# A decoder layer with eight experts: weight columns read ahead of the first tile, TensorE's loop written out

### What is the reference?

```python
x = x + attn(layernorm(x))             # 64 sequences x 64 tokens, 128 wide, 16 heads
x = x + xattn(layernorm(x), ctx, ctx)
x = x + ffn(layernorm(x))

def ffn(x):
    x = x + msa(layernorm(x, ln1_w, ln1_b))
    xf = layernorm(x, ln2_w, ln2_b)
    one_hot = one_hot_of(argmax(xf @ gate_w + gate_b))         # 8 experts
    h = gelu(einsum('td,edh->teh', xf, w1))                    # 128 -> 512
    y = einsum('teh,ehd->ted', h, w2)                          # 512 -> 128
    return x + einsum('te,ted->td', one_hot, y)
```

### What does the change do?

The registers for all 39 columns are filled in three reads of 13 columns each, after the table's semaphore and before the semaphore of the weights' second half. TensorE's steps no longer use the loop helper: 41 steps are written out. Each step's operations and waits stay as they were, with constants where the loop had the loop variable. The other engines' programs are unchanged.

```diff
@@ -1026,13 +1026,7 @@
-            columns = {}
-
             def expert_step(s, least, r, turn, at, run):
-                if at == 0:
-
-                    ks = [k for k in range(-2, run - 1) if behind(s, least, -k, SLOT_TILES) is not None]
-                    columns.update(zip(ks, weight_columns(s + ks[0], len(ks))))
                 j = behind(s, least, 0, SLOT_TILES)
...
-                    col = columns[at - 1]
+                    col = columns[j]
...
-                    col = columns[at - 2]
+                    col = columns[j]
...
             pe.wait_ge(tables, 1)
+            columns = [c for first in range(0, SLOT_TILES, 13) for c in weight_columns(first, min(13, SLOT_TILES - first))]
             pe.wait_ge(w_lo, 2)
-            expert_pipeline(pe, expert_step, 2)
+            for s in range(SLOT_TILES + 2):
+                expert_step(s, s, s % RING, s // RING, 0, 0)
```

### Where does the old version spend its time?

One profiled execution on the slowest core, in us unless ns is written; L12 is line 12 of the kernel. 1 busy time (PEld: TensorE's weight loads), 2 busy tenths in 40 slices (PEclk: granted clock), 3 DMA queues, 4 the chain that ended last, 5 costly groups with the idle time before them and its releaser, 6 DMA issues.

```text
span 654.3 us, 27659 instructions
## 1 busy us (share of the span) xinstructions
PE 521.0 (80%) x11284; PEld 371.5 (57%) x11285; DVE 415.1 (63%) x1144; ACT 270.3 (41%) x482; POOL 184.4 (28%) x273
## 2 busy tenths in 40 slices
PE   2489999999999999999999999994741077677760
PEld 1245666666666677666776777763641066565650
DVE  5557777777566666667665666546657255566662
ACT  1033343343344444444565665645410044444440
POOL 4511121121112122121111111002487623444450
PEclk9999999999999999999999999998655577787795
DMA  9801111111122222221111111100011111111119
GB/s 284 293 31 39 51 60 36 48 56 38 52 70 81 76 77 72 72 73 59 61 59 60 60 60 60 61 25 1 22 36 44 32 44 45 45 45 48 48 40 256
DMA packets 56168, 44.58 MB, mean 68 GB/s; under 512 B 6704, under 2 KB 53552, under 8 KB 55840
## 3 DMA queue, kind: packets, MB, share of 16 engines
q1 hardware_dynamic: 53536, 34.66, 17.7%
q0 software_dynamic: 2272, 4.67, 2.1%
q10 hardware_dynamic: 288, 4.19, 1.5%
HBM read 14.64 MB, written 16.28 MB: 47 GB/s over the span
## 4 chain that ended last, share of the span: by engine, by line
PE 58%; issue 10%; DVE 9%; POOL 8%; DMA 8%; SPq 4%; ACT 3%; POOLq 0%; DVEq 0%; ACTq 0%
PE psum L842 18%; PE psum L905 8%; POOL slots L395 6%; PE psum L891 6%; PE psum L962 5%; DMA apart<-qkT 5%; PE psum L849 5%; DVE mrow L567 3%; PE psum L970 3%; SPq L303 2%; PE psum L1067 2%; PE psum L954 2%; PE psum L922 2%; PE psum L1052 1%; PE psum L931 1%
## 5 line engine op out<-in xcount | busy, mean ns | idle before, releaser
L567 DVE TENSOR_REDUCE mrow<-psum 128x16 bf16<-128x1024 f32 x96 | 117.4, 1223 | 111.4 <-PE psum L842 110.9
L430 ACT ACTIVATE probT<-psum 128x1024 f32<-128x1024 f32 x96 | 98.3, 1024 | 104.7 <-PE psum L891 104.7
L842 PE MATMUL psum<-apart,qkT 32*64 32x256 f32 x3072 | 135.3, 403 | 6.5 <-DMA apart<-qkT 2.5
L891 PEld LDWEIGHTS psum<-own,mrow 64*64 64x64 bf16 x3072 | 55.9, 107 | 37.3 <-issue 37.3
L364 POOL TENSOR_TENSOR veps<-mom,eps 128x2 f32<-128x2 f32 x48 | 9.7, 203 | 218.2 <-DVE mom L598 218.2
L842 PEld LDWEIGHTS psum<-apart,qkT 32*64 32x64 f32 x3072 | 46.5, 131 | 43.3 <-issue 24.3
L905 PEld LDWEIGHTS psum<-probT,vb 128*18 128x18 f32 x3072 | 45.0, 97 | 38.5 <-issue 36.6
L891 PE MATMUL psum<-own,mrow 64*64 64x64 bf16 x3072 | 66.6, 194 | 0.0
L905 PE MATMUL psum<-probT,vb 128*18 128x64 f32 x3072 | 61.6, 221 | 1.7 <-ACT probT L430 1.7
L1041 PE MATMUL psum<-consts,xs 128*128 128x128 f32 x39 | 13.2, 339 | 52.3 <-DMA xs<-slots 27.7
L377 POOL TENSOR_TENSOR x<-x,rows 128x256 f32<-128x256 f32 (+1 forms) x32 | 24.3, 759 | 101.7 <-DVE xn L637 99.7
(11 more groups left out here) (135 smaller groups left out, 1004.3 us busy)
## 6 DMA issues: line engine op xcount, KB each, us to landing
apart<-qkT SPq DMA_DIRECT2D x192, 64.0 KB, 1.9
slots<-zero SPq DMA_DIRECT2D x48, 193.5 KB, 3.0
w<-in_w ACTq DMA_DIRECT2D x2, 2048.0 KB, 13.3
xs<-slots SPq DMA_DIRECT2D x39, 64.5 KB, 1.8
ctxT<-in_ctx SPq DMA_DIRECT2D x16, 128.0 KB, 2.7
y<-results SPq DMA_DIRECT2D x4, 512.0 KB, 6.1
out_x<-y SPq DMA_DIRECT2D x4, 512.0 KB, 4.9
results<-ys,result_row POOLq DMA_INDIRECT x39
```

The costliest lines, as they stand in the source:

```text
L430: nc.scalar.activation(probT[:, t, :], kq_ps, ACT.Exp, scale=SCALE).then_inc(a_exp, 1)
L567: nc.vector.tensor_reduce(mrow[:, t, :], qk_ps.rearrange("p (h s) -> p h s", h=HEADS), AX.X, ALU.max).then_inc(d_max, 1)
L842: last = mm(ps[64 * b:64 * b + 64, bank * 512 + later * 256:bank * 512 + later * 256 + 256], qkT[of, par, which, tok(t, b)], apart[of, par ...
L891: last = mm(kq_ps[of, h * SEQ:(h + 1) * SEQ], mrow[of, t, h:h + 1].broadcast_to([64, SEQ]), own[of, :], start=False, stop=True, skip_group ...
```

### What were the times without the change?

| | before |
|---|---|
| median of 3 runs | 659.75 us (658.82 to 661.55) |
| profiled execution | 656.2 us, span 654.3 us |
| TensorE matmul busy | 521.0 us (80% of the span) |
| VectorE busy | 415.1 us (63%) |
| ScalarE busy | 270.3 us (41%) |
| GpSimd busy | 184.4 us (28%) |
| "issue" in the chain that ended last | 10% of the span |

### What happened to the run time?

New time over old: 0.9481, so faster.

| | before | after |
|---|---|---|
| median | 659.29 us (657.3 to 661.55, 4 runs) | 625.12 us (624.57 to 625.64, 4 runs) |
| ratio | | 0.9481, 95% interval 0.9448 to 0.9513 |
| span of the profiled execution | 654.3 us | 623.0 us |
| first transpose to last store of the tiles | 523.27 to 636.19: 112.9 us | 525.12 to 604.95: 79.8 us |
| TensorE's granted clock in that stretch | 0.82 | 0.96 |

The kernel became 34.2 us faster, 9 us more than forecast. The stretch of the expert tiles shrank by 33.1 us.

What follows compares the result with a forecast made beforehand. The prediction held that TensorE's own program, stopping to read columns into registers, holds up all engines in the expert tiles. Savings of 23.5 + 4.5 - 3 = 25 us gave a forecast of 635 us, range 627 to 646.

Steps and rivals of the forecast that it cites:

- The gaps lie on the path, 23.5 us: Expert tiles: TensorE's seven waits for "issue" ahead of transposes starve ACT, DVE and POOL, so removing them saves 23.5 us.
- 39 columns at 0.38 us fit in the idle 20 us: Ahead of the first tile: reading all columns costs at most 15 us, hidden in TensorE's idle time; delay taken as 0.
- The rival, that the gaps are the fetching of instructions: TensorE's tile program: written out, it still stalls 4.2 us every six tiles and starts late, about 663 us; chance of slower 0.03.
- Catching up between the gaps, 4.5 us: Expert tiles: without gaps, tiles of 2.1 us speed up by 0.15 us on 30 tiles, saving 4.5 us.
- The jumps of the other engines' loops, 3 us: Tile loops of DVE, ACT, POOL and SyncE: their kept jumps, no longer hidden, cost an estimated 3 us in five passes.

### Why was the prediction right in direction and too small?

**The main cause.** The gain comes from the register reads, which stopped TensorE for 24.6 us in the tiles and, by the granted clock that fell behind the long stops, slowed it for about 7 us more. With TensorE's loop and its jumps kept and only the reads taken out of it (most tiles were then multiplied by other experts' weights, in the same amount of work), the kernel took 626.3 us, practically the changed kernel's 625.1 us; with the program written out but the columns still read in blocks it took 658.0 us against the 659.9 us of before. Writing the program out is only what makes it possible to name 39 registers. Below, "the tile stretch" is the time from the first transpose of the expert tiles to their last store: 112.9 us before, 79.8 us after.

**The gaps lie on the path, 23.5 us: right, and one gap short.** The forecast took TensorE's seven waits for "issue" ahead of a transpose in the tiles as time lost by all. They are gone, and the tile stretch shrank by 33.1 us, of which they are 23.5. An eighth gap, 1.1 us at 631.11 where the last two columns were read, stood ahead of an up product, and the forecast, which looked at transposes alone, left it out. It is gone too: 24.6 us.

**39 columns at 0.38 us fit in the idle 20 us: right in the outcome, wrong in the price.** The forecast divided the 1.50 us gap of a four-column block by four and called that an upper bound. With the reads moved to where nothing hides them, 39 columns took 19.1 us, 0.49 each. With the program written out and the columns read in blocks of seven, the gaps were 3.5 us, 0.5 a column. Four columns so take 2.0 us of the sequencer, of which the trace shows 1.2 to 1.5 us as idle; the rest is likely to have passed while the array worked off queued products, which was not measured by itself. An idle time is a lower bound of the price of what the sequencer does in it. In the changed kernel the table was ready at 505.0 and the first transpose came at 525.1: 20.1 us for 19.1. That the reads delayed nothing was in part luck: they fitted with 1 us to spare, where the forecast counted 5.

**The rival, that the gaps are the fetching of instructions: refuted as their main part.** Without the loop the seven-column gaps went from 4.2 to 3.5 us, and with jumps but no reads 0.2 us of idle time was left at a jump, made up one tile later. In the written-out program of 41 steps no product of TensorE waited for "issue". The Trainium skill's page "Runtime: NRT & Kernel Launch", section "Instruction fetch mechanics", says that fetching runs ahead in a straight line and that a taken branch out of the fetched window stalls. The straight program without such waits agrees with the first part; whether the jump here leaves the window, and how much of the 0.6 us a gap is such a stall, no run here shows. The same section of the Trainium skill puts the load of a register, as the runtime does it, at about 200 ns. Here a column of the table cost 0.49 us with all that the program does for it, and for this sum the measurement decides.

**Catching up between the gaps, 4.5 us: the step that failed.** The forecast saw tiles of 2.1 us on average between gaps and guessed that 0.15 us on 30 tiles could be won. Measured, it is 33.1 - 24.6 = 8.5 us: 7.3 us in the 29 tiles behind the ninth (62.1 us without gaps before, 54.8 us after) and about 1.1 us in the first nine. The 2.1 us were a mean of one tile at 2.6 to 2.8 us right behind each gap, at a granted clock of 0.50 (1.2 GHz; 0.66 on average in one pass of five), and of tiles at 1.8 to 2.3 us later. The pass that the forecast took, at a mean clock of 0.90, was also the mildest of the five; the other four had 0.80. The gap itself brought the clock down. It was shown by filling the gap: in the kernel written out with the reads in blocks, four products whose results nobody uses were added ahead of each block's reads. TensorE then stood idle for 0.2 us at most, the granted clock stayed at 1.00, the tile behind the gap took 1.94 us, and a pass of six tiles fell from 16.3 to 15.2 us while TensorE did more work; less its interruption it took 11.4 us, as in the changed kernel. The page "TensorE: Matmul & The Clock Gate" of the Trainium skill, section "What's actually happening", describes such a clock, set by how busy the array was of late; the granted clock of 0.50 behind the gaps, and of 1.00 with the gaps filled, agrees.

**The jumps of the other engines' loops, 3 us: nothing.** With the tile loops of DVE, ACT, GpSimd and SyncE written out too, the 38 tiles from first to last transpose took 73.4 us, against 72.8 us in the changed kernel, and the median was not lower (628.1 against 625.1 us). That the rings of three buffers take up such a delay is the likely reason; it was not tested.

**The sum.** 23.5 + 4.5 - 3 = 25 us became 24.6 + 8.5 - 0 = 33.1 us in the tile stretch; the medians differ by 34.2 us. The missed gap (1.1 us), the catching up (4.0 us) and the jumps (3 us) all pushed the same way, and the range ended 2 us above the measured time.

### What carries over to other kernels?

A gap on TensorE can be dearer than its length: look at the granted clock and at the spacing of the work right behind it, and count the slow stretch with the gap (1.4 us behind gaps of 3.8 to 4.5 us here). Count the gaps ahead of every kind of instruction, not of one. Registers that addresses depend on are best read where the engine idles anyway, and their price is taken from a place where the sequencer has nothing queued, since an idle time behind queued work shows only part of it. What remains of a mean pace when the gaps are subtracted is not the pace that comes back: take the spacing of undisturbed tiles (1.8 to 1.96 us here, not 2.1).

### What did the runs show of the hardware?

A register read costs TensorE's sequencer about 0.5 us a column however it is grouped: 0.49 by 13, 0.51 by 7, 0.55 one at a time. Matrix products queued ahead of the reads run while they go on (3.65 us of products, 0.20 us idle), so the array can be kept at work, and at full clock, through a stop of its sequencer. Ten stops of 3.4 to 4.5 us, in the kernel before and in the one written out with the reads in blocks, were followed by a tile at a granted clock of 0.50 or 0.51 in eight cases and of 0.64 and 0.66 in two. With one stop of at most 0.5 us in every tile it stayed at 1.00. Between these lengths the runs differ: a stop of 1.50 us was followed, after 2.1 us of work, by a tile of 2.77 us at 0.50, while behind stops of 1.22, 1.26 and 1.34 us the clock was still 1.00 in the next two tiles.
